# A mixture of experts ahead of three attention layers: the experts' products in plain fp32, all weights resident, results summed in PSUM

## The edit

- Products of experts: one fp32 product each, straight from the loaded weights and from xT, in place of three fp16 ones. No splitting of weights or hidden blocks is left on ScalarE and GpSimd.
- All ten blocks of weights have a buffer of their own, and the loads wait for nothing; the shared halves now come first. Many small loads are packed into a few.
- The results of all ten blocks are summed in banks 6 and 7; VectorE adds them to x once, at the end.
- The token's weight is applied to the up product instead (`weighted`), with weights spread over 128 partitions by eight fp16 products and copied out by ScalarE (`cwb`). The gate's choice is worked out with comparisons in place of max and max_index, and stands ahead of the loop over the experts.
- Leaky is one activation of ScalarE (Prelu), in place of a copy on ScalarE and a maximum on VectorE.
- The position networks and the spreading share banks 4 and 5 (`SIDE`).

```diff
         first = Space()
-        wload_ring = [first.take(3 * D) for _ in range(N_WLOAD)]
-        w16_ring = [first.take(3 * D).bitcast(F16).rearrange("p (c m) -> p c m", c=2) for _ in range(N_W16)]
-        wload = [wload_ring[e % N_WLOAD] for e in range(NE)]
-        w16 = [w16_ring[e % N_W16] for e in range(NE)]
+        wload = [first.take(3 * D) for _ in range(NE)]
...
+        weighted = [first.take(S) for _ in range(2)]
+        hT = [first.take(S) for _ in range(3)]
...
+        cwb = [w[:].rearrange(f"p {dims} -> p ({dims})") for w, dims in (
+            (xT_own, "k n"), (blend, "k n"), (x_own, "t d"), (ytmp, "t d"),
+            (qsq, "t h d"), (qraw, "t h d"), (qn, "t h d"), (orow, "t h d"))]
...
+        SHARED = NE - E
+        MLP_TURN = ((1, 3), (5, 7))
+        MLP_HIDDEN, MLP_HEADS = (2, 4), (6, 8)
+        MLP_START, MLP_FIRST_NORM = (-1, 0), (1, 2)
+        MLP_ROWS, MLP_NORM = (3, 5), (4, 6)
+        SIDE = (4, 5)
...
+        def y_bank(t):
+            return bank[6 + t // 2][:, (t % 2) * D:(t % 2 + 1) * D]
...
             load_expert(sp, 0)
+            load_expert(sp, 1)
+            load_expert(sp, 2)
             mlp_rows(sp, 0)
-            load_expert(sp, 1)
             mlp_rows(sp, 1)
...
             load_expert(sp, 3)
-            sp.dma_start(w2s, a["mlp_w2"]).then_inc(mlp_weights_loaded, 16)
-            sp.dma_start(b2s, a["mlp_b2"]).then_inc(mlp_weights_loaded, 16)
+            sp.dma_start(mlp_tile, a["mlp_weights"]).then_inc(mlp_weights_loaded, 16)
+            load_expert(sp, 4)
+            sp.dma_start(row_tile[:, DH:7 * DH + 3 * H], bcast_rows(a["rows"], 6 * DH + 3 * H)).then_inc(small_loaded, 16)
+            sp.dma_start(column_tile[:], a["columns"]).then_inc(small_loaded, 16)
+            sp.dma_start(mask8[:], a["masks"]).then_inc(small_loaded, 16)
             sp.dma_start(flag[:], bcast_rows(a["flag"], 2)).then_inc(flag_loaded, 16)
-            for e in range(4, N_WLOAD):
+            load_in_weights(sp, 0)
+            for e in range(5, NE):
                 load_expert(sp, e)
...
-            for e in range(N_WLOAD, NE):
-                sp.wait_ge(*weights_halved(e - N_WLOAD))
-                load_expert(sp, e)
-                if e == N_WLOAD:
-                    load_in_weights(sp, 0)
             for pair in range(N_BIAS):
...
+            pool.wait_ge(consts_ready, 1)
+            nc.gpsimd.tensor_tensor(pick, ident16[0:2 * E, 0:E].unsqueeze(2).to_broadcast([2 * E, E, P]),
+                                    ident16[0:2 * E, E:2 * E].unsqueeze(2).to_broadcast([2 * E, E, P]), ALU.add).then_inc(picks_ready, 1)
...
-            def weights_low(e):
-                pool.wait_ge(w_high, e)
-                nc.gpsimd.tensor_tensor(w16[e][:, 1], wload[e], w16[e][:, 0], ALU.subtract).then_inc(w_low, 1)
-            def hidden_low(e):
-                pool.wait_ge(h_high, e + 1)
-                nc.gpsimd.tensor_tensor(h16[:, e % 2, 1], hT[e % 2], h16[:, e % 2, 0], ALU.subtract).then_inc(h_low, 1)
...
+            def gate_logits():
+                pe.wait_ge(gate_low, 1)
+                pe.wait_ge(gate_max, 1)
+                for t in range(T):
+                    o, tile = bank[SIDE[1]][:, t * E:(t + 1) * E], slice(t * P, (t + 1) * P)
+                    for k in range(KC):
+                        for xn_, wn in ((0, 0), (0, 1), (1, 0)):
+                            pe.matmul(o, x16[:, xn_, k, tile], wt16[:, wn, k, :], start=(k == 0 and xn_ == 0 and wn == 0), stop=False)
+                    ins = pe.matmul(o, condb, wgT, start=False, stop=True)
+                ins.then_inc(gate_done, 1)
+            def turn_token_weights():
+                pe.wait_ge(cw_ready, 1)
+                for t in range(T):
+                    ins = pe.transpose(bank[SIDE[1]][:].bitcast(F16)[0:2 * E, t * P:(t + 1) * P],
+                                       cw16[:, t, :, :].rearrange("p c e -> p (c e)"), ident16[:])
+                ins.then_inc(cwT_done, 1)
+            def spread_token_weights(pair):
+                if pair == 0:
+                    pe.wait_ge(picks_ready, 1)
+                    pe.wait_ge(cwT_copied, 1)
                 else:
+                    pe.wait_ge(cwb_copied, 2 * pair)
+                if pair == 2:
+                    pe.wait_ge(mlp_hT, 1)
+                if pair == 3:
+                    pe.wait_ge(mlp_read, T)
+                for j in range(2):
+                    pe.matmul(bank[SIDE[j]][:], pick[:, 2 * pair + j, :], cwT16, start=True, stop=True).then_inc(cwb_done, 1)
...
             def gate_up(e):
 
-                pe.wait_ge(*weights_halved(e))
+                pe.wait_ge(expert_loaded[e], 16)
+                if e == 0:
+                    pe.wait_ge(xT_copied, KC)
 
                 await_(pe, h_ready, e - 1)
-                products = 0
                 for w in range(2):
                     o = bank[2 * w + e % 2][:]
                     for c in range(KC):
-                        for wn, xn_ in ((0, 0), (0, 1), (1, 0)):
-                            ins = pe.matmul(o, w16[e][:, wn, w * D + c * M:w * D + (c + 1) * M], x16[:, xn_, c],
-                                            start=(c == 0 and wn == 0 and xn_ == 0), stop=(c == KC - 1 and wn == 1))
-                            if e == 1:
-                                gate_logit(products)
-                            products += 1
+                        ins = pe.matmul(o, wload[e][:, w * D + c * M:w * D + (c + 1) * M], xT[:, c, :],
+                                        start=(c == 0), stop=(c == KC - 1))
                 ins.then_inc(gu_done, 1)
 
             def down(e):
-                pe.wait_ge(h_low, e + 1)
-                await_(pe, y_added, T * (e - 1))
-                for stage in range(2):
-                    if e - 1 in MLP_TURN[stage]:
-                        pe.wait_ge(mlp_hT, 2 * stage + MLP_TURN[stage].index(e - 1) + 1)
-                if e - 1 in MLP_HIDDEN:
-                    pe.wait_ge(mlp_read, T * (MLP_HIDDEN.index(e - 1) + 1))
-                if e - 1 in MLP_HEADS:
-                    pe.wait_ge(brow_done, MLP_HEADS.index(e - 1) + 1)
-                wdh, wdl = (w16[e][:, half, 2 * D:3 * D] for half in range(2))
+                pe.wait_ge(h_ready, e + 1)
                 for t in range(T):
-                    o = bank[4 + 2 * (e % 2) + t // 2][:, (t % 2) * D:(t % 2 + 1) * D]
-                    hh, hl = (h16[:, e % 2, half, t * P:(t + 1) * P] for half in range(2))
-                    pe.matmul(o, hh, wdh, start=True, stop=False)
-                    pe.matmul(o, hh, wdl, start=False, stop=False)
-                    pe.matmul(o, hl, wdh, start=False, stop=True).then_inc(y_done, 1)
-            def first_gate_up():
-                pe.wait_ge(w_scaled, 1)
-                pe.wait_ge(x_high, KC)
-                for part, (wn, xn_) in enumerate(((0, 0), (1, 0), (0, 1))):
-                    if part == 1:
-                        pe.wait_ge(first_w_low, 1)
-                    if part == 2:
-                        pe.wait_ge(x_low, KC)
-                    for w in range(2):
-                        for c in range(KC):
-                            ins = pe.matmul(bank[2 * w][:], w16[0][:, wn, w * D + c * M:w * D + (c + 1) * M], x16[:, xn_, c],
-                                            start=(part == 0 and c == 0), stop=(part == 2 and c == KC - 1))
-                ins.then_inc(gu_done, 1)
-            first_gate_up()
+                    pe.matmul(y_bank(t), hT[e % 3][:, t * P:(t + 1) * P], wload[e][:, 2 * D:3 * D],
+                              start=(e == 0 and t % 2 == 0), stop=(e == NE - 1), skip_group_check=True).then_inc(y_done, 1)
+            def side_banks_read(e):
+                if e == MLP_TURN[0][0]:
+                    pe.wait_ge(cwb_copied, 4)
+                if e == MLP_HIDDEN[0]:
+                    pe.wait_ge(cwb_copied, 6)
+                if e == MLP_TURN[0][1]:
+                    pe.wait_ge(cwb_copied, 8)
+                if e == MLP_TURN[1][0]:
+                    pe.wait_ge(mlp_read, 2 * T)
+                if e == MLP_TURN[1][1]:
+                    pe.wait_ge(brow_done, 1)
+            gate_up(0)
+            pe.wait_ge(x_low, KC)
+            gate_logits()
             gate_up(1)
+            turn_token_weights()
             for e in range(NE):
                 if e + 2 < NE:
                     gate_up(e + 2)
-                if e == 0:
-                    pe.wait_ge(gate_max, 2)
-                elif e in MLP_TURN[0] + MLP_TURN[1] + MLP_HIDDEN + MLP_HEADS:
-                    pe.wait_ge(y_added, T * e)
+                if e < E // 2:
+                    spread_token_weights(e)
+                down(e)
+                side_banks_read(e)
                 for stage in range(2):
                     if e in MLP_TURN[stage]:
-                        network_turn(MLP_TURN[stage].index(e), stage, free_banks(e))
+                        network_turn(MLP_TURN[stage].index(e), stage, SIDE)
```

(192 more changed lines are left out.)

174 lines of the change are left out of this document (65 added, 109 removed).

## The computation

```python
x = x + moe(x)                      # this change acts here; S = 512 rows, D = 256, per batch
x = x + attention_1(x); x = x + attention_2(x); x = x + attention_3(x)

def moe(x):                         # E = 8 experts, K = 2 of them chosen for a token
    logits = (x @ wt.T + (g @ wg.T) / GE_TEMP) / (1 + 1 / GE_TEMP)
    scores = softmax(logits)
    topk_w, topk_idx = top_k(scores, 2)
    topk_w = topk_w / (topk_w.sum(-1) + 1e-20)
    gp = leaky(einsum('th,ehm->etm', x, w_gate))     # leaky(v) = v if v >= 0 else 0.01 v
    up = einsum('th,ehm->etm', x, w_up)              # m = 128
    y_all = einsum('etm,emh->eth', gp * up, w_down)
    y = sum over the two chosen experts of topk_w * y_all
    p = (leaky(x @ sw_gate) * (x @ sw_up)) @ sw_down # the shared expert, 256 wide
    return y + p

def rel_pos_bias(n, w0, b0, g0, w1, b1, g1, w2, b2): # for attention_2 and attention_3
    h = silu(ln(pos @ w0 + b0, g0)); h = silu(ln(h @ w1 + b1, g1)); h = h @ w2 + b2
```

## The kernel as it stood

| what | value |
|---|---|
| median of 3 runs | 376.07 us (375.66 to 393.79) |
| the profiled execution, its time | 374.36 us |
| its span on the slowest core | 372.6 us (cores 362.1 to 372.6) |
| busy, of the span | PE 317.4 us (85%), DVE 300.5 (81%), ACT 242.1 (65%), POOL 146.9 (39%) |

### Profiler output for the unedited kernel

The page is one execution under the profiler, slowest core; times in us unless marked ns, Lnnn a source line. Parts: engine busy times, 40 slices in busy tenths (PEclk is TensorE's granted clock), DMA queues, the critical chain, the costliest instruction groups (busy, mean ns, idle before and its releaser), DMA issues.

```text
span 372.6 us, 9306 instructions; the slowest of 8 cores (362.1 to 372.6 us)
## 1 busy us (share of the span) xinstructions
PE 317.4 (85%) x3310; PEld 255.6 (69%) x3310; DVE 300.5 (81%) x933; ACT 242.1 (65%) x636; POOL 146.9 (39%) x208
## 2 busy tenths in 40 slices
PE   2479979697879999978978799999888977999893
PEld 1156646343858999968867489999767864888682
DVE  0286999978689999997385889999984677999964
ACT  3246554334379999997214699999985034799950
POOL 3182449146653222100165645555200347465201
PEclk9857999899999999999999699999999987899999
DMA  4749991000704544473000032532621000000000
GB/s 127 220 109 299 329 328 58 0 5 3 258 14 157 172 162 157 127 234 106 4 0 0 6 81 75 168 105 73 182 76 58 0 2 1 17 16 7 19 2 28
DMA packets 18846, 35.24 MB, mean 95 GB/s; under 512 B 3920, under 2 KB 10576, under 8 KB 17776
## 3 DMA queue, kind: packets, MB, share of 16 engines
q1 hardware_dynamic: 18224, 29.39, 26.6%
q10 hardware_dynamic: 576, 5.24, 3.9%
HBM read 31.99 MB, written 0.34 MB: 87 GB/s over the span
## 4 chain that ended last, share of the span: by engine, by line
PE 31%; DVE 28%; ACT 16%; issue 10%; POOL 6%; DMA 6%; SPq 1%; DVEq 0%; POOLq 0%; ACTq 0%
ACT over L1273 7%; PE bank L812 6%; PE bank L978 5%; ACT over L1283 4%; DVE over L1766 4%; DMA over<-in_experts_dram 3%; DVE over L1776 3%; PE bank L966 3%; PE bank L967 3%; DMA qB<-qT 3%; PE bank L839 2%; PE bank L733 2%; DVE x L1511 2%; DVE over L1403 2%; POOL rstd L543 1%
## 5 line engine op out<-in xcount | busy, mean ns | idle before, releaser
L1273 ACT ACTIVATE over<-over,nmax 128x512 f32<-128x512 f32 (+3 forms) x160 | 91.3, 574 | 4.1 <-DVE nmax L1766 4.1
L1766 DVE CUSTOM_DVE_ANT_0 over<-bank,bias_space,sn 128x512 f32<-128x512 f32 (+3 forms) x160 | 86.4, 555 | 5.6 <-PE bank L967 4.5
L1776 DVE SCALAR_TENSOR_TENSOR over<-bank,over 128x512 f16<-128x512 f32 (+1 forms) x128 | 73.6, 582 | 11.0 <-ACT over L1283 10.6
L1283 ACT ACTIVATE over<-bank 128x512 f16<-128x512 f32 (+1 forms) x128 | 65.6, 519 | 13.4 <-PE bank L978 12.5
L978 PE MATMUL bank<-ident,over 128*128 128x128 f32 x416 | 66.8, 279 | 7.0 <-DVE over L1776 5.6
L978 PEld LDWEIGHTS bank<-ident,over 128*128 128x128 f32 x416 | 48.0, 143 | 16.8 <-ACT over L1273 8.5
L966 PE MATMUL bank<-kh,qT 128*128 128x512 f16 (+3 forms) x160 | 49.3, 318 | 4.2 <-DMA qB<-qT 2.0
L967 PE MATMUL bank<-kl,qB 65*128 65x512 f16 (+3 forms) x160 | 49.6, 318 | 0.0
L647 POOL TENSOR_TENSOR qs<-qn,qs 128x512 f16<-128x512 f32 (+1 forms) x21 | 20.9, 996 | 56.8 <-DVE qs L1708 56.8
L997 PE MATMUL bank<-vh,over 128*128 128x64 f16 x416 | 41.4, 193 | 0.5 <-DVE over L1776 0.5
L999 PE MATMUL bank<-vh,over 128*128 128x64 f16 x416 | 41.4, 193 | 0.0
(11 more groups left out here) (175 smaller groups left out, 734.8 us busy)
## 6 DMA issues: line engine op xcount, KB each, us to landing
bias_space<-bias_rows SPq DMA_DIRECT2D x16, 512.0 KB, 4.5
bias_space<-in_bias_dram SPq DMA_DIRECT2D x4, 1280.0 KB, 14.5
bias_space<-in_bias_dram ACTq DMA_DIRECT2D x4, 1280.0 KB, 6.6
over<-in_experts_dram SPq DMA_DIRECT2D x10, 384.0 KB, 7.1
over<-in_L_cond_Wq_dram SPq DMA_DIRECT2D x2, 1024.0 KB, 7.7
over<-in_L_cond_Wout_dram SPq DMA_DIRECT2D x2, 1024.0 KB, 8.3
qB<-qT SPq DMA_DIRECT2D x14, 128.0 KB, 2.8
wq<-in_L_cond_Wq_dram SPq DMA_DIRECT2D x1, 1024.0 KB, 9.5
```

What stands on the lines that cost most here:

```text
L1273: nc.scalar.activation(w, w, ACT.Exp, bias=nmax[it.n % 2][:, t, h:h + 1], scale=-1.0, accum_out=rsum[it.n % 2][:, t, h:h + 1]).then_inc(ex ...
L1283: nc.scalar.activation(prh[h][:, at:at + n], psT[number % 2][:, 0:n], ACT.Copy, scale=PROB_SCALE).then_inc(prT_high, 1)
L1766: vec.tensor_tensor_reduce(pr[h][:, offs[t]:offs[t] + n], psS[number % 3][:, 0:n], bt, negd, sn[it.n % 2][:, t, h:h + 1], ALU.add, ALU.min ...
L1776: vec.scalar_tensor_tensor(prl[h][:, at:at + n], psT[number % 2][:, 0:n], PROB_SCALE, prh[h][:, at:at + n], ALU.mult, ALU.subtract).then_i ...
```

## A guess before measuring

VectorE paced the experts' stage before; TensorE was to bound it next. Loop start 22 us plus 47 (37 work, 5 half clock, 5 waits) ends it at 69 against 91 us; 376 less 21 gives 355 us, range 345 to 366.

## On the chip

Slower: a run takes 2.7% more time than it did.

| | before | after |
|---|---|---|
| median | 376.72 us (4 runs) | 387.03 us (4 runs, 384.24 to 388.30) |
| ratio to before | | 1.0269 (95%: 1.0202 to 1.0337) |
| span of the profiled execution, slowest core | 372.6 us | 384.3 us |
| PE busy | 317.4 us | 332.2 us |
| DVE busy | 300.5 us | 274.9 us |

The account below looks back on a forecast made before the run.

Parts of the forecast that it names:

- the gain of 21 us: Whole kernel: the experts' stage was to end at 69 us against 91 us, so 376 less 21, about 355 us.
- the price of an fp32 product: Experts' products on TensorE: four fp32 of 512 columns 1.89 us, twelve fp16 2.75 us; about 1.5 us less per expert.
- 37 us of TensorE work at full clock: Loop over the experts, networks included: TensorE's counted work, before about 5 us of half clock and 5 us of waits.
- The strongest rival: Experts' products: fp32 at 128 rows costs twice, some 19 plus 9 us more, near 384 us; slower by over 2%: 0.03.
- VectorE's relief: Experts' stage: additions to x 15.1 us and leaky step 7.9 us off, token weights 5.5 us on; some 17 us less.
- Waits and half clock: Experts' loop on TensorE: about 5 us of waits from shared banks, about 5 us of half clock near 20 to 30 us.
- The loop began: Start of the experts' loop: earlier, with nothing split ahead and the choice of experts done near 22 us.
- What follows the stage: After the experts' stage: the tail and the attention layers were to stay unchanged.

## Review

### Why the prediction was wrong

The forecast was 355 us (345 to 366), 21 us faster than before; the change made the kernel slower, 387 against 377 us. Two things have to be told apart: why the gain of 21 us did not come (point 2), and why the kernel became slower than before (point 1).

1. **The main cause of the loss.** In the changed kernel TensorE bounds the experts' stage, and the new order of the work makes it wait where it can catch nothing up: VectorE reads the banks that networks and token weights share, and works a network's first norm, only after the next hidden block. With those reads and norms moved ahead of the hidden block, and nothing else changed, the kernel took 377.61 us, ratio to before 1.0017 (0.9973 to 1.0060), in place of 1.0269 (1.0202 to 1.0337). By these ratios that is 2.5%, nearly all of the loss; in the profiled executions the stage's end moved from 93.9 to 86.7 us, the mean of the cores, 7.2 of the 9.5 us. The waits were 3.1, 1.3 and 1.0 us on every core, and on core 1 half clock behind the longest cost 1.7 us more.

   The loss goes with the order and not with the kind of product. The new order with three fp16 products for eight of the ten experts, split as before, took 384.73 us, ratio 1.0245 (1.0044 to 1.0445), as slow as with fp32; the old order with fp32 products took 376.55 and 378.58 us beside 374.10 to 376.35 us of the kernel before.

2. **The step of the prediction that failed: the price of an fp32 product.** The prediction said that four fp32 products of 512 columns took 1.89 us, so that an expert costs TensorE 1.5 us less than with fp16. It took records for products. The row showed four records of a line that makes two products for a network, as the kernel's source shows: one product for each of two halves of the contraction. Each fp32 product of the program is two records, and each record takes 0.43 us at 512 columns and full clock, twice what an fp16 record takes. So an expert's gate and up products took 3.44 us, about twice what the prediction read, and the down products 1.73 us, again about twice: 51.7 us for ten experts, where the fp16 records took about 2.6 and 1.3 us, 39 us in all. TensorE got 13 us more work where the forecast had 15 us less. (Even with its own reading the prediction's rows give 1.3 us less for an expert, 0.86 for gate and up and half of that for down, and not 1.5.)

   In the loop over the experts the forecast counted 37 us of TensorE work at full clock. On core 1 the groups of the chain there add up to some 62 us, each taken at full clock: 22 us of the difference is the price of eight gate and up groups and ten down groups, the other 3 us other work than was counted. With 5.4 us of waits and 1.7 us of half clock that makes the 69.5 us that the loop took, from 26.5 to 96.0 us, where the forecast had 47.

   The Trainium skill, in "FP8 and Floating Point Precision", section "TensorE Precision Notes", says that true fp32 takes four passes through the array. The trace agrees in price: two records of 0.43 us for 512 columns, against one of 0.215 us in fp16, is a factor of four.

3. **The strongest rival had nearly the right time, in part by luck.** It said about 384 us, if fp32 at 128 output rows cost twice what the prediction read for a product with 16 output rows. The rows do not matter: in the changed kernel four records of the 16-row product take 1.82 us, eight of 128 rows 3.44 us. The doubling lies in the count of records.

4. **But the price of fp32 is not by itself the loss.** The kernel before with fp32 products alone, and the gate's small loads and the first experts' weights issued ahead of the networks' rows, took 369.26 us, ratio 0.9786 (0.9734 to 0.9839): faster than before. On its slowest core TensorE was busy without a gap from 9.2 us to the end of the stage, which came at 78.7 us in the mean of the cores. It carries 13 us more of products, but the splitting that it waited for (7.1 us for GpSimd near 14 to 21 us on the slowest core of the kernel before) and the half clock behind that wait (granted clock 0.50 from 20 to 30 us on the same core) are gone. How much of the gain is the loads' own is not parted: with fp32 but the old order of loads it took 376.55 and 378.58 us, and the moved loads with fp16 products were not run. The other way round, with three fp16 products and no splitting in the changed kernel, it took 380.08 us, ratio 1.0077: less work by 12.4 us brought the stage's end only 6.6 us forward, as waits of 3.6, 3.1, 2.7 and 1.7 us for VectorE stood in the way. So in the new order the extra work of fp32 does cost time, but less than its amount.

5. **VectorE's relief was forecast rightly and was worth little.** The forecast took 17 us off VectorE for the additions to x, the leaky step and the new products with the token weights; these came to 1.6 us in place of 16.8, nothing in place of 7.9, and 5.5 us. Over the whole kernel its busy time fell by 25.6 us. In the stage it stopped being the limit, so most of that turned into idle time.

6. **Waits and half clock** were put at 5 us each, both of them on the path. On core 1 the waits from 20 to 80 us were 6.4 us. Taking each group at its full-clock time, the half clock cost 3.1 us in the first expert's gate and up products (6.49 against 3.44 us), 1.95 in the second's (5.40 against 3.44), and 1.7 in the two groups behind the 3.1 us wait. (For the first expert this is read from the records, whose starts lie 0.85 us apart and not 0.43; the granted clock stands at 1.00 there, and at 0.66 from 20 to 25 us.) The sizes were nearly right, so this step did not make the forecast miss; what it left out is that the reads' part of the waits came from the order of the work and could be removed. The loop began at 26.4 us and not at 22 us: the gate's choice on VectorE ran from 19.8 to 26.1 us.

7. **What follows the stage did not change,** as forecast: on core 1 the second attention layer's start moved by 9.9 us with the stage's 10.1.

Of the token weights' share: with their turning, spreading and copying left out, the stage ended 6.3 us earlier, at 87.6 us; that gain overlaps with the one in point 1, since both take the 3.1 us wait away. And the reads are not all that the new order costs: with them moved, the kernel was still 8.4 us slower than the old order with fp32 products and the gate's loads first (377.61 against 369.26 us on the same chip). Its slowest core still waited 2.7 us for the gate's choice. What the rest of the new order (sums in PSUM, leaky on ScalarE, gate first) costs or gives piece by piece was not parted.

### What to carry to other kernels

Before pricing a product from a row, divide the row's count by the products that the source line makes: where there are two records for one, the price of one product is two spacings. When relief of one engine makes another the limit, look at each place where the new limit waits for the old one: here each read that stood behind a later block's work cost its full length, and the busy limit made none of it up. Short waits can be dearer than they look: waits of 3.6 to 5.5 us early in the stage, with half clock behind them, went with a stage that ended some 11 us later.

### What the runs showed of the hardware

- An fp32 product of 128x512 is two records with starts 0.43 us apart at full clock, 0.86 us for the product; fp16 0.215 us. In the changed kernel on core 1 the first eight records took 6.49 us, on a TensorE that had done eight short transposes and stood idle for 0.8 us before.
- In the kernel before with fp32 products alone, idle gaps of 3.6 to 5.5 us on four cores were followed by 14 to 17 us of half clock (an estimate from the granted clock from 15 to 40 us) under an almost unbroken stream of products, while the four cores without the gap stayed at full clock (granted clock 0.50 to 0.55 against 1.00 from 20 to 30 us), and the two groups ended the stage 11.6 us apart in the mean. The Trainium skill, in "TensorE: Matmul & The Clock Gate", section "What's actually happening", says that idleness brings the throttled state and activity releases it. The trace agrees on the first; the half clock outlasted the gap by 14 us or more here, although TensorE was busy in nearly all of it.
- Small loads can hold up such a stage: the gate's three loads, 10 KB together, issued behind the broadcast of the networks' rows, landed after 8.5 to 11.1 us on the four cores with that gap and after 4.0 to 5.8 us on the four without. With them and two experts' weights issued first, no core had the gap.
